# Attention and routed experts on one core: the engines' order within a pair of heads

**Trace summary.** The page is one execution under the profiler, slowest core; times in us unless marked ns, Lnnn a source line. Parts: engine busy times, 40 slices in busy tenths (PEclk is TensorE's granted clock), DMA queues, the critical chain, the costliest instruction groups (busy, mean ns, idle before and its releaser), DMA issues. The chain is left out here.

```text
span 1201.9 us, 27488 instructions
## 1 busy us (share of the span) xinstructions
PE 1087.9 (91%) x8436; PEld 857.9 (71%) x8437; DVE 884.9 (74%) x2571; ACT 835.5 (70%) x2047; POOL 717.5 (60%) x887
## 2 busy tenths in 40 slices
PE   5999999999999999999999999899599999999950
PEld 3776766666766666776766676666489899999940
DVE  6787988888888878888888897878358444444439
ACT  5777867776777777776777777767366666766645
POOL 3443545754773675476467547636537776666657
PEclk9899999999999999999999999999879999999985
DMA  6876656655665656566566656877535222222127
GB/s 185 227 202 169 185 159 173 192 163 153 201 171 151 189 170 168 163 187 172 161 186 171 173 167 175 272 234 236 179 88 144 86 88 76 77 72 64 50 76 275
DMA packets 138112, 193.17 MB, mean 161 GB/s; under 512 B 19215, under 2 KB 110871, under 8 KB 137992
## 3 DMA queue, kind: packets, MB, share of 16 engines
q1 hardware_dynamic: 128840, 174.83, 51.6%
q0 software_dynamic: 9152, 16.88, 4.1%
HBM read 103.26 MB, written 90.33 MB: 161 GB/s over the span
## 5 line engine op out<-in xcount | busy, mean ns | idle before, releaser
L546 POOL TENSOR_SCALAR shared<-shared,rinv 128x512 f32<-128x512 f32 x512 | 348.7, 693 | 323.4 <-DVE rinv L696 312.3
L592 ACT ACTIVATE shared<-shared,nmax 128x512 f32<-128x512 f32 x512 | 366.2, 716 | 216.4 <-DVE nmax L690 216.4
L690 DVE CUSTOM_DVE_ANT_0 shared<-bank,shared 128x512 f32<-128x512 f32 x512 | 325.4, 681 | 19.5 <-PE bank L863 10.8
L1178 POOL DMA_INDIRECT y_dram<-yb,home x158 | 178.1, 1127 | 86.3 <-issue 59.2
L712 DVE STREAM_TRANSPOSE turned<-shared 128x512 f32<-128x512 f32 x256 | 167.1, 691 | 46.2 <-issue 23.7
L882 PE MATMUL bank<-idn,shared 128*128 128x128 f32 x1024 | 150.7, 285 | 18.6 <-ACT pt_e L598 8.3
L1387 PE MATMUL bank<-shared,act_h 128*128 x1264 | 155.5, 277 | 1.0 <-DVE yb L1314 0.7
L314 POOL DMA_INDIRECT xs_dram<-copies,slot x128 | 134.9, 1054 | 34.3 <-issue 22.4
L882 PEld LDWEIGHTS bank<-idn,shared 128*128 128x128 f32 x1024 | 111.9, 143 | 60.6 <-POOL shared L546 36.5
L1387 PEld LDWEIGHTS bank<-shared,act_h 128*128 128x128 f32 x1264 | 149.6, 194 | 1.4 <-issue 1.4
L893 PE MATMUL bank<-pt_e,v_sb 128*64 128x256 f32 x1024 | 124.6, 385 | 14.5 <-DVE q_lo L675 13.8
(11 more groups left out here) (154 smaller groups left out, 1970.1 us busy)
## 6 DMA issues: line engine op xcount, KB each, us to landing
pt_dram<-turned SPq DMA_DIRECT2D x512, 128.0 KB
pt_d<-pt_dram SPq DMA_DIRECT2D x128, 512.0 KB, 4.5
xb<-xs_dram SPq DMA_DIRECT2D x79, 129.0 KB, 2.2
shared<-in_experts SPq DMA_DIRECT2D x16, 514.0 KB, 5.6
shared<-y_dram SPq DMA_DIRECT2D x32, 256.0 KB, 6.6
shared<-roll_dram SPq DMA_DIRECT2D x4, 768.0 KB, 7.9
y_dram<-yb,home POOLq DMA_INDIRECT x158, 2.5
xs_dram<-pad_sb SPq DMA_DIRECT2D x17, 129.0 KB, 2.4
```

Of the source, the lines that this page charges most:

```text
L546: pool.tensor_scalar(tile, tile, rinv[:, 2 * v + hh:2 * v + hh + 1], 1.0, ALU.mult, ALU.mult)\
L592: act.activation(prob[:, v, hh, :], prob[:, v, hh, :], ACT.Exp, bias=nmax[:, n:n + 1], scale=-1.0, accum_out=rsum[:, n:n + 1]).then_inc(ex ...
L690: dve.tensor_tensor_reduce(prob[:, v, hh, :], score_bank(v, hh)[:], strips[:, 2 * i + hh, v * P:v * P + S], -1.0, BIG, ALU.add, ALU.min, n ...
L1178: pool.indirect_dma_start(y_dram, bass.IndirectOffsetOnAxis(ap=home[:, j, c:c + 1], axis=0), yb[:, j, c, :], None, bounds_check=TOP * T - ...
```

**Old kernel.**

- median of 3 runs: 1199.34 us
- profiled execution: 1203.76 us
- its span: 1201.9 us
- PE busy: 1087.9 us (91%)
- DVE busy: 884.9 us (74%)
- ACT busy: 835.5 us (70%)
- POOL busy: 717.5 us (60%)
- score tile on VectorE, L690: 681 ns
- exponential on ScalarE, L592: 716 ns
- copy of a transposed tile on ScalarE, L598: 589 ns
- one turning on VectorE, L712: 691 ns
- one scaling on GpSimd, L546: 693 ns

**Reference program.**

```python
x = x + attn(layernorm(x), Wq, Wk, Wv, Wo, rel_bias)
#   scores = q @ k.T + bias ; softmax ; @ v ; @ Wo
x = x + ffn(layernorm(x), keys, w1, b1, w2, b2, rw, rb)
#   logits = -|x - keys|^2 + x @ rw.T + rb
#   top 4 of 16 experts, softmax of their logits
#   sum of w * (gelu(x @ w1[e].T + b1[e]) @ w2[e].T + b2[e])
```

**Change tried.** Nothing is computed otherwise; only orders and the places of rare work change. The last copy of transposed weights on VectorE goes to ScalarE, so one semaphore counts all four. TensorE alternates single transposes with projections, and projects the output before the values. VectorE takes the first two reciprocals earlier and its rare work in two places: between tile 0's scores and its reciprocal, and ahead of the last reciprocal. ScalarE takes the exponentials of tile 1 after its copies.

```diff
+        ROUTE_DVE = {2: (0, 1, 2), 3: (3,), 4: (7, 8, 9), 5: (15, 16)}
+        ROUTE_DVE_LATE = {3: (4, 5, 6), 4: (13, 14), 5: (10, 11, 12)}
-        SCATTER_AT = 5 * TC + 1
+        SCATTER_AT = [(5, 0), (5, 1)] + [(i, v) for i in (6, 7, 8, 9) for v in range(3)] + [(10, 0), (10, 1)]
...
# ScalarE, step(b, i)
+                if exists(two[0]):
+                    context(*two)
                 if i == NPR - 1 and b < LAST:
                     tokens_hi(b + 1)
-                if exists(two[0]):
-                    context(*two)
                 exps(b, i, 0, 0)
                 exps(b, i, 0, 1)
...
                 if goes_on(up[0]):
                     values(*up, ps_a)
-                exps(b, i, 1, 0)
                 if exists(one[0]):
+                    weights_t(*one, 2, 1)
                     weights_t(*one, 3, 0)
-                exps(b, i, 1, 1)
                 if goes_on(up[0]):
                     queries_hi(*up, ps_a)
-                    keys_hi(*up, ps_t[0])
                 if exists(one[0]):
                     weights_t(*one, 3, 1)
+                if goes_on(up[0]):
+                    keys_hi(*up, ps_t[0])
+                exps(b, i, 1, 0)
                 if i in ROUTE_ACT and exists(b - 1):
                     route_act(act, b - 1, ROUTE_ACT[i])
+                exps(b, i, 1, 1)
...
# VectorE, step(b, i)
-                first(b, i)
                 scores(b, i, 0, 0)
                 scores(b, i, 0, 1)
+                extras(b, i)
+                reciprocal(b, i, 0)
                 scores(b, i, 1, 0)
                 scores(b, i, 1, 1)
-                reciprocal(b, i, 0)
-                if exists(one[0]):
-                    weights_t(*one, 2, 1)
-                extras(b, i)
                 turn_blocks(b, i, 0)
-                reciprocal(b, i, 1)
                 if goes_on(up[0]):
                     queries_lo(*up, ps_a)
                     keys_lo(*up, ps_t[0])
                 scores(b, i, 2, 0)
+                reciprocal(b, i, 1)
                 scores(b, i, 2, 1)
+                scores(b, i, 3, 0)
                 turn_blocks(b, i, 1)
-                scores(b, i, 3, 0)
                 scores(b, i, 3, 1)
                 reciprocal(b, i, 2)
+                late_extras(b, i)
                 reciprocal(b, i, 3)
...
# TensorE, step(b, i)
                 if exists(one[0]):
-                    weights_t(*one, 2)
+                    weights_t(*one, 2, 0)
...
-                if goes_on(up[0]):
-                    if exists(two[0]):
-                        pe.wait_ge(c_cp, n - 1)
-                    project_v(up[1], ps_a)
...
                 if exists(two[0]):
                     project_out(*two)
+                if goes_on(up[0]):
+                    if up[0] > b:
+                        pe.wait_ge(xlo_rdy, up[0] + 1)
+                    project_v(up[1], ps_a)
                 if exists(one[0]):
-                    weights_t(*one, 3)
+                    weights_t(*one, 2, 1)
+                    weights_t(*one, 3, 0)
                 if goes_on(up[0]):
                     pe.wait_ge(v_cp, n + 2)
                     project_q(up[1], ps_a)
+                if exists(one[0]):
+                    weights_t(*one, 3, 1)
+                if goes_on(up[0]):
                     if exists(one[0]):
-                        pe.wait_ge(pt_act, 3 * n - 1)
+                        pe.wait_ge(pt_cp, 4 * n - 1)
                     project_k(up[1], ps_t[0])
                 aside(b, i)
                 scores(b, i, 2)
                 scores(b, i, 3)
+                aside_mid(b, i)
                 if exists(one[0]):
                     if goes_on(up[0]):
                         pe.wait_ge(qlo_rdy, n + 2)
...
                     weigh(*one)
-                aside_mid(b, i)
...
# GpSimd, step(b, i): the scatters now come ahead of the routing's own steps
                     normalise_probs(b, i, v)
-                    if (i, v) == (1, 0) and b < LAST:
+                    if (i, v) == (0, 3) and b < LAST:
                         rsqrt(b + 1)
+                    for n, q in scatters_at(b, i, v):
+                        route_pool(pool, n, q)
```

More of the change, by code:

```diff
@@ L201, in layer_kernel @@
                                                        ("s_rdy", "neg_rdy", "exp_rdy", "rinv_rdy", "norm_rdy"))
-        t_rdy, pt_act, pt_dve = sem("t_rdy"), sem("pt_act"), sem("pt_dve")
+        t_rdy, pt_cp = sem("t_rdy"), sem("pt_cp")
         tr_rdy, pt_wr, pt_rd = sem("tr_rdy"), [sem(f"pt_wr{v}") for v in range(2)], [sem(f"pt_rd{v}") for v in range(2)]
@@ L439, in layer_kernel @@
         EARLY_TABLE = {5: (0, 1), 6: (2, 3), 7: (4, 5)}
-        ROUTE_DVE = {2: (0, 1, 2), 3: (3,), 4: (5, 6, 7, 8, 9), 5: (15, 16), 6: (10, 11, 12)}
-        ROUTE_DVE_FIRST = {4: (4,), 5: (13, 14)}
+        ROUTE_DVE = {2: (0, 1, 2), 3: (3,), 4: (7, 8, 9), 5: (15, 16)}
+        ROUTE_DVE_LATE = {3: (4, 5, 6), 4: (13, 14), 5: (10, 11, 12)}
         ROUTE_PE = {3: 0}
@@ L444, in layer_kernel @@
         ROUTE_ACT = {3: 0, 5: 1}
-        ROUTE_POOL = {(2, 0): ("rstd",), (3, 1): ("copy",)}
-        SCATTER_AT = 5 * TC + 1
+        ROUTE_POOL = {(2, 2): ("rstd",), (3, 2): ("copy",)}
+        SCATTER_AT = [(5, 0), (5, 1)] + [(i, v) for i in (6, 7, 8, 9) for v in range(3)] + [(10, 0), (10, 1)]
+        assert len(SCATTER_AT) == SCATTERS and NPR == 8
         def scatters_at(b, i, v):
[L450 to L455, removed]
+            if 0 <= b - 2 < LAST - 1 and (i + NPR, v) in SCATTER_AT:
+                yield b - 2, SCATTER_AT.index((i + NPR, v))
+            if 0 <= b - 1 < LAST - 1 and (i, v) in SCATTER_AT:
+                yield b - 1, SCATTER_AT.index((i, v))
+            if b == LAST and i >= 5:
+                here, span = (i - 5) * TC + v, (NPR - 5) * TC
+                for q in range(here * SCATTERS // span, (here + 1) * SCATTERS // span):
+                    yield LAST - 1, q
         phase = ctx.enter_context(ExitStack())
@@ L556, in step @@
                             route_pool(pool, b - 1, stage_no)
-                    for n, q in scatters_at(b, i, v):
-                        route_pool(pool, n, q)
             rsqrt(0)
@@ L598, in weights_t @@
                 act.activation(pt_e[:, hh, :, (v - 2) * P:(v - 1) * P], ps_t[hh][:].rearrange("p (j q) -> p j q", j=TC), ACT.Copy)\
-                    .then_inc(pt_act, 1)
+                    .then_inc(pt_cp, 1)
             def context(b, i):
@@ L636, in drain @@
                 context(LAST, NPR - 2)
-                weights_t(LAST, NPR - 1, 2, 0)
-                weights_t(LAST, NPR - 1, 3, 0)
-                weights_t(LAST, NPR - 1, 3, 1)
+                for v in (2, 3):
+                    for hh in range(2):
+                        weights_t(LAST, NPR - 1, v, hh)
                 context(LAST, NPR - 1)
@@ L696, in reciprocal @@
                 dve.reciprocal(rinv[:, 2 * v:2 * v + 2], rsum[:, 2 * v:2 * v + 2]).then_inc(rinv_rdy, 1)
[L698 to L702, removed]
             def turn_blocks(b, i, v):
@@ L733, in routing_constants @@
                     dve.tensor_tensor(lconst[:], lrow[:], ps_t[1][:, 0:NE], ALU.subtract).then_inc(lc_rdy, 1)
[L735 to L743, removed]
             def extras(b, i):
-                if i == 1 and exists(b - 1):
-                    residual(b - 1)
                 if b == 0:
@@ L758, in extras, with late_extras @@
                             moments_of(dve, b + 1, 0, stage_no, st_rdy, mv_rdy, ve_rdy)
-                    if i == 5:
+                    if i == 6:
                         normalise(dve, b + 1, 0, xn, rstd_rdy, xn_rdy)
+                    if i == NPR - 1:
+                        tokens_lo(b + 1)
                 if exists(b - 1):
                     for stage_no in ROUTE_DVE.get(i, ()):
+                        route_dve(dve, b - 1, stage_no)
+            def late_extras(b, i):
+                if (b, i) == (0, 1):
+                    routing_constants(1)
+                if exists(b - 1):
+                    if i == 1:
+                        residual(b - 1)
+                    for stage_no in ROUTE_DVE_LATE.get(i, ()):
                         route_dve(dve, b - 1, stage_no)
@@ L768, in step @@
             def step(b, i):
-                one, up = before(b, i, 1), pair_after(b, i, 1)
-                first(b, i)
+                up = pair_after(b, i, 1)
                 scores(b, i, 0, 0)
                 scores(b, i, 0, 1)
+                extras(b, i)
+                reciprocal(b, i, 0)
                 scores(b, i, 1, 0)
                 scores(b, i, 1, 1)
-                reciprocal(b, i, 0)
-                if exists(one[0]):
-                    weights_t(*one, 2, 1)
-                extras(b, i)
                 turn_blocks(b, i, 0)
-                reciprocal(b, i, 1)
                 if goes_on(up[0]):
@@ L784, in step @@
                 scores(b, i, 2, 0)
+                reciprocal(b, i, 1)
                 scores(b, i, 2, 1)
```

(33 more changed lines are left out.)

**After the run.** Run time went down by 2.8%.

The changed kernel takes 1165.91 us (median of 4 runs, 1163.84 to 1169.13) against 1198.88 us (median of 4) for the kernel before: a ratio of 0.9722, with a 95% interval of 0.9691 to 0.9754, or 33 us less.

A forecast was written before the change was run, and what follows sets the result against it. The prediction took a loop over four engines, once per pair of heads, to bound the attention stage. Gains of 0.2 + 0.2 = 0.4 us or slightly less over 63 steps made 22 us, so 1177 us, range 1158 to 1198.

The forecast's parts named there:

- One quiet step takes 12.54 us.: Attention stage: a step without rare work was read as 409.69 - 397.15 = 12.54 us, to gain 0.2 us.
- Rare work lengthens steps by 0.5 us, half of it vanishes.: Attention stage: routing and layer-norm work, meant for gaps, adds about 0.5 us per average step; about half should vanish.
- The new loop over four engines takes 12.3 us.: Attention stage, once per pair of heads: durations of the changed loop's instructions sum to 12.3 us; TensorE's own work about 11.7.
- The turning waits for a scatter.: Attention step: VectorE's turning of blocks waits 1.55 us for GpSimd's normalising, which stands behind a scatter of 1.05 us.
- A copy moves to ScalarE, the transposes are interleaved, so TensorE does not wait.: Attention step: a 0.67 us VectorE copy moves to ScalarE (0.59 us); transposes alternate with projections, sparing TensorE waits for copies.
- The strongest way to the other side: Attention loop: second exponentials behind every copy and the early reciprocal's wait add 0.4 us, giving 1224 us; slower had chance 0.09.
- The stage of experts is untouched.: The experts' stage, outside the attention stage: the change was claimed to leave it as it was; no size given.

**Why the prediction was right and where it missed.**

The time, 1165.9 us, lies in the range of 1158 to 1198, and faster by over 0.5% had a chance of 0.80. The forecast of 1177 was a gain of 22 us where 33 came. That the gain came out as near as this is in part luck: the settled sequences gained 0.84 us a step where 0.35 to 0.4 was forecast, and the first sequence lost 5 us, which was not foreseen.

**What the gain is, stated outright.** The attention stage is close to the limit of TensorE, whose own work takes about 11.7 us of a step in both kernels (an estimate: the shortest times of its groups of instructions add up to 11.69 us before and 11.74 after, and no step of any run is shorter than 11.65). Scatters on GpSimd and routing on VectorE pushed the average settled step to 13.01 us; after, it is 12.17, and TensorE is busy 199.4 of 200 us in place of 191. The gain has two halves. With the scatters and GpSimd's order changed alone the kernel took 1182.1 us against 1201.1 (ratio 0.9854), a gain of 17.5 us; with everything changed but these it took 1185.3 us (ratio 0.9871), a gain of 15.5, and the product of the two ratios is that of the whole change. The second half comes from VectorE's rare work standing in its waits, and that needs the new orders: with the scatters and the rare work moved but the old orders, the kernel took 1229.6 us, as a copy that TensorE needed came behind the rare work (39.5 us of waits in 600). The new orders need the rare work's places as well: with the scatters and the orders changed but the rare work in its old places it took 1189.6 us, more than the 1182.1 with the scatters alone. Put back alone in the changed kernel, and by the ratios to the kernel before, rare work costs 23 us, TensorE's order 42 (part of it for a wait for the next tokens that moves along), and a late first reciprocal 13.

**"One quiet step takes 12.54 us."** This step of the argument failed. The prediction took the 12.54 us from 397.15 to 409.69 of the kernel before for a quiet step. The stretch lies across two steps with scatters (5 and 6), and one of these scatters, 1.05 us at 407.70, was in the rows that were read. A step with no scatter and little other rare work takes 11.65 to 11.92 us in the kernel before (steps 0 to 2 of the second sequence). Hence the 0.2 us of gain forecast for each quiet step is nearly absent: 0.13 in step 2 of a settled sequence (11.87 to 11.74), and step 1 of the second sequence went from 11.65 to 11.76.

**"Rare work lengthens steps by 0.5 us, half of it vanishes."** This is the term that was mis-sized, as it was measured from the false quiet step. From the floor of about 11.7 us it was 13.01 - 11.7 = 1.3 us, and 0.84 of it went. The fraction, 0.65, was not far from the guess; the base was too small by 0.8 us.

**"The new loop over four engines takes 12.3 us."** The prediction added up one path through VectorE and ScalarE by the lengths of its instructions. It came out 0.5 us too long: in the changed kernel VectorE takes 11.77 us from the first score tile of a step to that of the next.

```profile
417.09 0.69 DVE L695 CUSTOM_DVE_ANT_0 shared<-bank,shared 128x512 f32<-128x512 f32 x1
...
417.70 0.69 DVE L695 CUSTOM_DVE_ANT_0 shared<-bank,shared 128x512 f32<-128x512 f32 x1
...
428.86 0.69 DVE L695 CUSTOM_DVE_ANT_0 shared<-bank,shared 128x512 f32<-128x512 f32 x1
```

The sum took the whole length of each instruction, but in a row they overlap: score tiles of 0.69 us start 0.61 us apart, and two copies of 0.59 us take 1.08 together. As the old quiet step was read 0.7 us too long as well, the two errors largely cancelled in the difference of 0.2 us. The 11.7 us given beside it for TensorE's own work had no row behind it; the traces bear it out. Loop and work are now nearly equal: TensorE is hardly ever idle, and the loop has so little slack that a late first reciprocal cost quiet steps 0.5 us.

**"The turning waits for a scatter."** Right, and the half of the gain that was foreseen best. In the rows read the wait was 1.55 us, with a scatter of 1.05 us ahead of the scaling; from 130 to 730 us, VectorE's waits for GpSimd at the turning were 13.5 us and are gone in the changed kernel, and its waits there with no releaser named fell from 16.3 us to 7.2. The prediction put the wait down to the late reciprocal as well. Both count: with the scatters in their old places step 0 takes 13.25 us for 11.76 when the reciprocal is early, and 13.26 for 11.88 when it is late; and with the reciprocal alone made late again quiet steps lose 0.5 us.

**"A copy moves to ScalarE, the transposes are interleaved, so TensorE does not wait."** Right in direction for the two together, and too lightly weighed: with the copy on ScalarE and the transposes in pairs as of old, the changed kernel took 1208.6 us, slower than before. With the copy left to VectorE, TensorE's old order had steps of 11.87 us. What the interleaving would do without the moved copy was not tried.

**"The strongest way to the other side": later exponentials and an early wait stretch the loop.** It did not come. The wait of about 1 us at the early reciprocal is there in a quiet step (0.98 us at 139.65 us of the span), but in all VectorE waits at its reciprocals 34.3 us from 130 to 730 us, for 42.3 before, and TensorE is not held up by it.

**"The stage of experts is untouched."** Right: from the last store of context to the end it is 338.2 us before and 337.9 after.

**Not foreseen: 5 us lost in the first sequence.** Its last step took 14.56 us and takes 20.60. The low part of the next tokens stands behind VectorE's wait for the last inputs now, and TensorE needs it:

```profile
113.00 0.69 DVE L670 TENSOR_TENSOR xnt_lo<-bank,xnt_hi 128x512 fp32r<-128x512 f32 x1 [6.19 <-DMA x_all<-in_x]
```

With VectorE's rare work alone put back in the changed kernel, where the tokens come first again, this step takes 15.28 us. Account of the 34.7 us between first and last context: first sequence +5.2, second -4.4, five settled ones -33.9, last -1.9 (and 0.3 in the drain).

**Left open.** The last sequence gains only 1.9 us, as its step 2 takes 19.07 us for 14.84. There the weighing waits 4.65 us for the turned weights, while the experts' parameters are loaded:

```profile
747.94 3.68 PE L892 MATMUL bank<-pt_d,v_sb 128*64 128x256 f32 x16 [4.65 <-DMA pt_d<-pt_dram]
```

With the scatters changed alone that step takes 17.93 us, and with all but them changed 15.97, so part goes with them. But with only VectorE's rare work put back it takes 14.21 us, with the scatters in their new places, so they do not decide it alone. What holds up the DMA was not tried. Nor was the kernel with the old orders in which only VectorE's copy is put ahead of the rare work, which would tell how much of the rest of the change the second half of the gain needs.

**What to carry to other kernels.**

Before calling a step quiet, line up all steps by their place in the pattern and look for the shortest: that is the floor, and the excess of the others is the prize. Rare work on a helper engine is hidden only in a wait that is really there and with nothing needed urgently behind it; the same move that is worth 23 us in one order cost 46 in another, where one copy of 0.67 us stood behind it. The orders of two engines that hand over the same few buffers are one choice, not two: TensorE's old order with ScalarE's new one was slower than either pair that belongs together. Parts of a reordering can need each other: put each back alone, and try the promising one alone, before adding up.

**What the chip showed besides.**

A pause of TensorE can cost more than its length. In the last step of the changed kernel's first sequence TensorE stood idle 6.21 us, until 113.75 us of the span, and then its matmuls of 128x256 took 0.41 us in place of 0.28 (the mean of this kernel's from 130 to 730 us; timeline, and windows as above):

```profile
113.75 0.58 PE L823 MATMUL bank<-wv_hi,xnt_lo 128*128 128x256 f32 x1 [6.21 <-DVE xnt_lo L670]
114.13 0.41 PE L824 MATMUL bank<-wv_lo,xnt_hi 128*128 128x256 f32 x1
```

```profile
107.00:117.00 10.00, 3.79 (x20) 3.60 (x20) 3.19 (x8) 2.44 (x6) 1.36 (x2) 0.70 0.40 124
117.00:121.30 4.30, 4.30 (x29) 2.96 (x30) 2.04 (x4) 3.66 (x8) 0.00 (x0) 0.91 0.49 124
121.40:128.10 6.70, 6.70 (x61) 4.91 (x58) 5.79 (x23) 5.39 (x14) 4.06 (x6) 1.00 0.46 112
```
